# A decoder layer on one core: the last token group in two halves from its experts on

## The edit

The last group (g = 3) becomes two parts of 256 tokens from its experts on: 16 expert blocks of width 256 for each half in place of 16 of width 512, and the second norm, the FFN and the third norm of each half by themselves. The FFN's relu of these two parts (pieces 12 to 19) is done by VectorE in place of ScalarE. `x2_h` and `x2_l` get a second buffer. The FFN's products of the last two parts use the PSUM banks 1, 2, 1, 2, 4, 1, 2, 4. The last norm is shared between ScalarE and VectorE by one tile each. The table `AT` has new values in every line; the three dummy matmuls that stood at u = 281 stand at u = 442.

```diff
-    "o_evac": (74, 135, 199, 265),
+    "o_evac": (65, 136, 200, 265, 328),
-    "z2": (84, 148, 204, 283),
+    "z2": (76, 150, 241, 283, 335),
-    "norm2": (93, 157, 216, 290),
+    "norm2": (85, 172, 256, 295, 359),
-    "f_first": (109, 127, 141, 163, 178, 191, 205, 221, 237, 240, 255, 264, 292, 294, 298, 301),
+    "f_first": (118, 122, 141, 164, 193, 206, 211, 253, 269, 289, 293, 309, 318, 341, 348, 361, 372, 376, 410, 415),
-    "f_frac": (115, 131, 144, 159, 179, 195, 214, 224, 243, 252, 261, 270, 293, 299, 300, 305),
+    "f_frac": (120, 141, 166, 180, 188, 205, 225, 260, 280, 295, 303, 318, 322, 348, 350, 367, 396, 397, 429, 442),
-    "f_mix": (126, 135, 154, 170, 188, 202, 216, 233, 247, 260, 263, 285, 296, 300, 304, 308),
+    "f_mix": (126, 163, 184, 191, 196, 219, 250, 264, 288, 300, 309, 330, 333, 352, 363, 389, 401, 431, 454, 466),
-    "f_relu": (124, 140, 150, 172, 188, 204, 219, 235, 247, 260, 269, 278, 297, 301, 305, 309),
+    "f_relu": (129, 184, 195, 198, 211, 236, 244, 274, 288, 325, 328, 332, 346, 367, 367, 398, 424, 453, 467, 473),
-    "f_second": (134, 150, 166, 182, 198, 215, 232, 246, 268, 271, 277, 289, 299, 303, 307, 313),
+    "f_second": (172, 200, 206, 208, 260, 269, 290, 291, 322, 339, 352, 359, 382, 398, 412, 414, 441, 460, 471, 497),
-    "consts": (37,),
+    "consts": (1,),
+    "rest": (442,),
...
-    PARTS = tuple((g, 0, TG) for g in range(G))
-    MOE = tuple((g, 0, TG) for g in range(G))
+    PARTS = ((0, 0, TG), (1, 0, TG), (2, 0, TG), (3, 0, TH), (3, TH, TG))
+    MOE = PARTS
-    FW = FB * len(PARTS)
+    FW = FB * (len(PARTS) - 2)
...
-        x2_h, x2_l = sb("x2_h", [P, GT], F32R), sb("x2_l", [P, GT], F32R)
+        x2_h, x2_l = ([sb(f"x2_{n}{i}", [P, GT], F32R)[:, :] for i in range(2)] for n in "hl")
...
-        F_BANK = (1, 2) * (FW // 2 - 2) + (1, 2, 4, 1)
+        F_BANK = (1, 2) * (FW // 2) + (1, 2, 1, 2, 4, 1, 2, 4)
...
+        RELU_DVE = (12, 13, 14, 15, 16, 17, 18, 19)
...
+            def f_relu(m):
+                f = m % FB
+                dve.wait_ge(S["mix"], m + 1)
+                dve.wait_ge(S["fout"], piece_free(AR, m) + 1)
+                ts(piece(act_f, m), f_cols(turn, m), fc[:, 3 * FB + f:3 * FB + f + 1], 0.0, ALU.add, ALU.max) \
+                    .then_inc(S["relud"], 1)
...
                 for p in due("norm3", u):
                     normalise(fin[PARTS[p][0] % 2], 2, p, S["res"],
-                              tiles_of(p) if p < NP - 1 else tiles_of(p)[:TH])
+                              tiles_of(p) if p < NP - 1 else tiles_of(p)[:TH // 2])
```

More of the change, by code:

```diff
@@ L37 @@
 AT = {
[L38 to L52, removed]
-    "o_evac": (74, 135, 199, 265),
-    "o_turn": (83, 151, 210, 268),
@@ L55 @@
-    "z2": (84, 148, 204, 283),
-    "stats2": (84, 151, 206, 283),
-    "var2": (85, 152, 213, 285),
-    "rstd2": (87, 146, 205, 298),
-    "norm2": (93, 157, 216, 290),
-    "x2_turn": (102, 169, 229, 287),
-    "x2_high": (93, 161, 223, 282),
-    "x2_low": (99, 168, 232, 293),
-    "f_first": (109, 127, 141, 163, 178, 191, 205, 221, 237, 240, 255, 264, 292, 294, 298, 301),
-    "f_whole": (110, 122, 142, 157, 174, 189, 206, 222, 236, 238, 250, 264, 291, 295, 299, 304),
-    "f_frac": (115, 131, 144, 159, 179, 195, 214, 224, 243, 252, 261, 270, 293, 299, 300, 305),
@@ L66 @@
-    "f_sine": (115, 134, 146, 165, 181, 197, 212, 226, 245, 248, 260, 273, 294, 298, 302, 306),
-    "f_mix": (126, 135, 154, 170, 188, 202, 216, 233, 247, 260, 263, 285, 296, 300, 304, 308),
-    "f_relu": (124, 140, 150, 172, 188, 204, 219, 235, 247, 260, 269, 278, 297, 301, 305, 309),
-    "f_second": (134, 150, 166, 182, 198, 215, 232, 246, 268, 271, 277, 289, 299, 303, 307, 313),
[L70 to L81, removed]
-    "consts": (37,),
-    "w1_low": (49,),
+    "mul_ue": (7, 53, 96),
+    "mul_uo": (20, 26, 83),
+    "mul_ve": (22, 48, 112),
+    "mul_vo": (21, 72, 114),
+    "inverse": (29, 86, 119),
+    "gelu": (22, 77, 117),
@@ new lines @@
+    "z1": (28, 88, 120),
+    "stats1": (37, 89, 121),
+    "var1": (37, 111, 122),
+    "rstd1": (34, 103, 120),
+    "norm1a": (36, 104, 143),
+    "norm1b": (37, 110, 140),
+    "xt_turn": (49, 120, 154),
+    "xt_high": (46, 120, 168),
+    "xt_low": (55, 121, 180),
+    "o_evac": (65, 136, 200, 265, 328),
+    "o_turn": (83, 151, 237, 271, 340),
+    "z2": (76, 150, 241, 283, 335),
+    "stats2": (78, 150, 246, 290, 347),
+    "var2": (81, 171, 247, 290, 350),
+    "rstd2": (77, 162, 247, 282, 397),
@@ new lines @@
+    "norm2": (85, 172, 256, 295, 359),
+    "x2_turn": (92, 187, 262, 301, 363),
+    "x2_high": (96, 186, 257, 301, 366),
+    "x2_low": (99, 188, 262, 308, 376),
+    "f_first": (118, 122, 141, 164, 193, 206, 211, 253, 269, 289, 293, 309, 318, 341, 348, 361, 372, 376, 410, 415),
+    "f_whole": (116, 136, 140, 164, 186, 202, 208, 255, 271, 285, 288, 301, 316, 334, 336, 358, 375, 384, 407, 423),
+    "f_frac": (120, 141, 166, 180, 188, 205, 225, 260, 280, 295, 303, 318, 322, 348, 350, 367, 396, 397, 429, 442),
@@ new lines @@
+    "f_sine": (121, 149, 171, 187, 191, 210, 225, 263, 281, 292, 301, 317, 325, 343, 349, 367, 387, 414, 436, 438),
+    "f_mix": (126, 163, 184, 191, 196, 219, 250, 264, 288, 300, 309, 330, 333, 352, 363, 389, 401, 431, 454, 466),
+    "f_relu": (129, 184, 195, 198, 211, 236, 244, 274, 288, 325, 328, 332, 346, 367, 367, 398, 424, 453, 467, 473),
+    "f_second": (172, 200, 206, 208, 260, 269, 290, 291, 322, 339, 352, 359, 382, 398, 412, 414, 441, 460, 471, 497),
+    "y_evac": (205, 298, 354, 466, 513),
@@ new lines @@
+    "out_turn": (223, 317, 367, 466, 560),
+    "z3": (223, 321, 387, 504, 579),
+    "stats3": (233, 327, 407, 529, 596),
+    "var3": (277, 333, 490, 534, 623),
+    "rstd3": (279, 387, 422, 557, 670),
+    "norm3": (287, 388, 587, 599, 676),
+    "mask": (2, 13, 22, 24, 32, 33, 41, 48, 50, 66, 68, 70),
+    "spread": (13, 24, 29, 38, 48),
+    "spread_copy": (10, 14, 28, 36, 49),
+    "sum": (3, 32, 51, 78),
+    "rows": (19, 39, 67, 76),
+    "consts": (1,),
+    "w1_low": (46,),
+    "rest": (442,),
@@ L210, in o_part @@
         def o_part(p):
-            return cut(o_ps, p)
+            return o_ps[:, 0:(PARTS[p][2] - PARTS[p][1]) * P]
         def y_cut(p):
@@ L226, in s4d_moe_ffn_decoder @@
         bc_ps = [bank[:, 1, :], bank[:, 2, :], bank[:, 2, :], bank[:, 2, :]] + [y_ps] * 4
-        REST = {281: 3}
+        REST = (3,)
         names = (
@@ L246, in s4d_moe_ffn_decoder @@
             "oev ot z2 stats2 var2 rstd2 xn2 x2t x2h x2l "
-            "fin whole frac sine mix relu fout "
+            "fin whole frac sine mix relu relud fout "
             "yev yt z3 stats3 var3 rstd3 res resd")
@@ L301, in tiles_in @@
             return range(TG) if k == 0 else tiles_of(p)
-        FIRST = {stage: G - len(at) for stage, at in AT.items() if len(at) < G and stage not in ("consts", "w1_low")}
+        FIRST = {stage: G - len(at) for stage, at in AT.items() if len(at) < G and stage not in ("consts", "w1_low", "rest")}
         FIRST.update({"mask": MR, "spread": 3, "spread_copy": 3})
@@ L308, in due, with relus @@
             return [i + FIRST.get(stage, 0) for i, at in enumerate(AT[stage]) if at == u]
+        RELU_DVE = (12, 13, 14, 15, 16, 17, 18, 19)
+        def relus(m, dve):
+            return sum((k in RELU_DVE) == dve for k in range(m + 1))
         LAST = max(max(at) for at in AT.values())
@@ L499, in _ @@
                     low(t)
-                if u in AT["w1_low"]:
+                for _ in due("w1_low", u):
                     weight_low(2, w1_l, w1_raw, w1_h, range(1))
@@ L651, in _ @@
                     act.wait_ge(S["x2t"], p + 1)
-                    if p >= 1:
-                        act.wait_ge(S["fin"], FB * PARTS[p][0])
-                    av(cut(x2_h, p), cut(turn_ps(p), p), ACT.Copy).then_inc(S["x2h"], 1)
+                    if p >= 2:
+                        act.wait_ge(S["fin"], FB * (PARTS[p][0] - 1))
+                    av(cut(x2_h[PARTS[p][0] % 2], p), cut(turn_ps(p), p), ACT.Copy).then_inc(S["x2h"], 1)
                 for m in due("f_relu", u):
-                    f_relu(m)
+                    if m not in RELU_DVE:
+                        f_relu(m)
                 for m in due("f_sine", u):
@@ L889, in f_frac @@
                 if m >= FB:
-                    dve.wait_ge(S["relu"], min(m - FB, FW - FB + m % FB) + 1)
+                    before = min(m - FB, FW - FB + m % FB)
+                    dve.wait_ge(S["relud" if before in RELU_DVE else "relu"], relus(before, before in RELU_DVE))
                 stt(f_cols(turn, m), f_ps(m), 0.1 * INV_TWO_PI, piece(whole, m), ALU.mult, ALU.subtract) \
                     .then_inc(S["frac"], 1)
+            def f_relu(m):
[4 more added lines that the diff above has]
+                    .then_inc(S["relud"], 1)
             def f_mix(m):
@@ L906, in _ @@
                     gate_mask(n)
-                if u in AT["consts"]:
+                for _ in due("consts", u):
```

(26 more changed lines are left out.)

## The program it belongs to

```python
x = layernorm(x + gelu(causal_conv(x, K)))          # K: the S4D kernel, by FFT
# experts: proj_in (8, 256, 128), proj_out (8, 128, 256), gates from ctx and itok
h = relu(einsum('edi,bsi->bsed', proj_in, x))
o = einsum('eid,bsed->bsei', proj_out, h)
x = layernorm(x + einsum('bsei,bse->bsi', o, gate))
# FFN, 128 -> 512 -> 128
hidden = x @ W1 + b1
q = hidden + (cos(theta)*w_real + sin(theta)*w_imag) * w_imag*sin(theta + hidden*0.1) * 0.1
x = layernorm(x + relu(q) @ W2 + b2)
```

## Where the time went without the edit

| what | value |
|---|---|
| median of 3 runs | 200.12 us (198.78 to 200.12) |
| profiled execution: its own time, its span | 199.72 us, 198.0 us |
| PE (TensorE matmul) busy | 170.0 us, 86% |
| DVE (VectorE) busy | 154.8 us, 78% |
| POOL (GpSimd) busy | 130.9 us, 66% |
| ACT (ScalarE) busy | 114.1 us, 58% |

### One profiled run, no edit

How to read it: one execution, slowest core, us unless ns; L and a number is a source line. 1 busy time by engine, 2 the same in 40 slices (tenths; PEclk the granted TensorE clock), 3 DMA queues, 4 the chain that set the end, 5 groups by cost and what they waited for, 6 DMA issues and landing times.

```text
span 198.0 us, 2433 instructions
## 1 busy us (share of the span) xinstructions
PE 170.0 (86%) x675; PEld 109.1 (55%) x675; DVE 154.8 (78%) x357; ACT 114.1 (58%) x202; POOL 130.9 (66%) x137
## 2 busy tenths in 40 slices
PE   0696799889999999798999999999998999876720
PEld 0342535456548475564787786777876778443200
DVE  7899797379869989999686689759599868937641
ACT  5659522344543745223986734976755887587731
POOL 7799483887753999973989576867955985300202
PEclk9999757999999999999999999999999999999795
DMA  3993000007503300399993000000001000010011
GB/s 93 337 417 122 2 0 0 2 2 130 85 0 119 96 3 3 84 136 149 247 161 79 0 0 0 3 0 3 0 0 53 5 0 0 0 53 0 2 53 53
DMA packets 5501, 12.33 MB, mean 62 GB/s; under 512 B 472, under 2 KB 600, under 8 KB 5232
## 3 DMA queue, kind: packets, MB, share of 16 engines
q1 hardware_dynamic: 5488, 12.18, 24.6%
HBM read 11.09 MB, written 1.10 MB: 62 GB/s over the span
## 4 chain that ended last, share of the span: by engine, by line
PE 57%; DVE 18%; ACT 11%; issue 8%; POOL 4%; ACTq 0%; POOLq 0%; DVEq 0%
PE bank L1035 12%; PE bank L1039 11%; PE bank L1036 11%; PE bank L995 5%; PE bank L1014 4%; PE bank L1128 3%; DVE scr L883 3%; PE bank L964 3%; PE bank L975 3%; POOL hb_l L483 2%; PE bank L1043 2%; ACT tbuf L534 2%; DVE uv L792 2%; POOL rs L472 2%; DVE tbuf L792 2%
## 5 line engine op out<-in xcount | busy, mean ns | idle before, releaser
L483 POOL TENSOR_TENSOR hb_l<-scr,hb_h 128x512 fp32r<-128x512 f32 x64 | 86.7, 1375 | 23.4 <-ACT hb_h L601 23.1
L601 ACT ACTIVATE hb_h<-scr 128x512 fp32r<-128x512 f32 x64 | 39.5, 626 | 34.0 <-DVE scr L883 33.7
L883 DVE SCALAR_TENSOR_TENSOR scr<-bank,gbuf 128x512 f32<-128x512 f32 x64 | 43.0, 683 | 9.8 <-PE bank L1039 7.9
L1035 PE MATMUL bank<-xt_h,win_h 128*128 128x512 f32 x64 | 29.9, 467 | 1.4 <-DVE scr L883 0.8
L472 POOL TENSOR_TENSOR rs<-ve,nhalf 128x4 f32<-128x4 f32 x11 | 11.4, 1041 | 29.1 <-DVE ve L812 27.9
L1039 PE MATMUL bank<-xt_l,win_h 128*128 128x512 f32 x64 | 25.3, 395 | 0.0
L1035 PE MATMUL bank<-hb_h,wout_h 128*128 128x512 f32 x64 | 25.1, 393 | 0.0
L1036 PE MATMUL bank<-xt_h,win_l 128*128 128x512 f32 x64 | 25.1, 392 | 0.0
L1039 PE MATMUL bank<-hb_l,wout_h 128*128 128x512 f32 x64 | 25.1, 391 | 0.0
L1036 PE MATMUL bank<-hb_h,wout_l 128*128 128x512 f32 x64 | 25.0, 390 | 0.0
L1128 PE MATMUL bank<-acts,w_sb 128*128 128x512 f32 x32 | 17.4, 635 | 3.0 <-ACT acts L627 3.0
(11 more groups left out here) (180 smaller groups left out, 294.5 us busy)
## 6 DMA issues: line engine op xcount, KB each, us to landing
gbuf<-gates SPq DMA_DIRECT2D x6, 1024.0 KB, 12.3
xs<-in_x_dram SPq DMA_DIRECT2D x2, 512.0 KB, 5.9
gbuf<-in_w_in_dram SPq DMA_DIRECT2D x1, 1024.0 KB, 9.4
gbuf<-in_w_out_dram SPq DMA_DIRECT2D x1, 1024.0 KB, 12.7
out_dram<-scr SPq DMA_DIRECT2D x4, 256.0 KB, 2.5
gbuf<-in_gate_id_dram SPq DMA_DIRECT2D x1, 512.0 KB, 10.0
gbuf<-in_gate_w_dram SPq DMA_DIRECT2D x1, 512.0 KB, 10.8
scr<-in_w_dram SPq DMA_DIRECT2D x1, 256.0 KB, 11.8
```

What stands on the lines that cost most here:

```text
L483: tt(hb_l[:, n % RING, w], gated[n % RING][:, w], hb_h[:, n % RING, w].bitcast(F32), ALU.subtract) \
L601: av(hb_h[:, n % RING, w], gated[n % RING][:, w], ACT.Copy).then_inc(S["hi"], 1)
L883: stt(gated[n % RING][:, w], h_ps[n % HR][:, w], 0.0, gate_g[g % NGB][:, e * GT + a * P:e * GT + b * P], ALU.max, ALU.mult).then_inc(S["ga ...
L1035: mm(dst, wh, vh, start=first, stop=False)
```

## Timing with the edit

The edit saved 2.6% of the run time.

The changed kernel takes 194.56 us (median, 193.93 to 194.7) against 199.45 us of the kernel before in the same comparison. The ratio is 0.9737, 95% interval 0.9697 to 0.9776. The profiled execution took 194.64 us, its span is 192.9 us (before: 199.72 and 198.0).

What follows compares the result with a forecast made beforehand. TensorE was taken to bound the kernel until about 169 us, then one dependent chain for 29 us. The tail's 8.5 us less, against 2 us of stalls, gave net 6.5: 200.1 to 193.6; predicted 193.5, range 187.5 to 199.5.

Steps and rivals of the forecast that it cites:

- the main mechanism: Behind the last expert product: halved pieces let the first half's norm and FFN overlap the second half, 8.5 us less.
- The three terms of the gain: Three stretches behind the last expert product: 8.5 to 5.5 us, 10.2 to about 7, 10.3 to about 8.
- the first term: Evacuation, second norm and turns until the FFN's first rounding: forecast to shrink from 8.5 to 5.5 us.
- the others: FFN pieces until the last second product, 10.2 to about 7 us; third norm and store, 10.3 to about 8.
- The relu: In the last group's FFN, relu leaves ScalarE; VectorE then carries three passes a piece, about 1.1 to 1.2 us.
- The price in the experts: Sixteen more expert blocks, with extra VectorE work, GpSimd's halved passes and a shorter lag: 2 us of stalls.
- TensorE itself should hardly lose: In the half-wide expert blocks, weight loads hide behind even shorter matmuls; four 128-column turns with loads take 0.60 us.
- nothing for the new order elsewhere, since TensorE has little idle time to win there: Outside the last group's tail, the new instruction order was counted as neither gain nor loss.
- The other side: Half blocks stall TensorE 0.3 us each over 32, tail shrinks by only 5 us: ends at 205; slower 0.09.

## Looking back

### Why the prediction was right, and where not

The prediction was 193.5 us, range 187.5 to 199.5; measured were 194.56. The direction and the main mechanism held, and the size nearly: I forecast 6.5 us less, reckoned from 200.1 us, and measured were 4.9 less, from 199.45. One step, that the order counts for nothing, did not hold.

- **Main cause.** The gain is the stretch from the evacuation behind the last expert product (ScalarE's copy of the experts' sum out of PSUM) to the end. It takes 29.0 us before and 20.1 us after, as 256 tokens are left in it where there were 512, and as the first half's FFN pieces fill the gaps of the second half's norm. VectorE was busy 13.0 of 18.7 us in its first two thirds before and 12.5 of 13.0 us after. Three kernels with the group split from its experts on and the relu on VectorE had 20.1 to 20.2 us there; they have the same order for the last group and three different ones ahead of it.
- **Does it need the split from the experts on?** That is argued and not fully shown. A kernel split only behind the experts had 28.2 us from the experts' end, of which 7.3 us were the first half alone, and took 207.79 us; one with both halves evacuated at once had 35.1 us and took 206.85 us. Both orders had waits of their own, and a well-laid one was not tried. The smaller parts of the change (second buffers, PSUM banks, the place of the dummy matmuls, the last norm by one tile on each engine) were not taken apart either.
- **The three terms of the gain.** I forecast 8.5 to 5.5 us for evacuation, norm and turns (transposes of 128 columns on TensorE), 10.2 to 7 for the FFN pieces, 10.3 to 8 for the third norm and the store. Measured: 6.5, 6.5 and 7.3 us. The sum is right, 20.3 for 20.5 us, but it is in part luck: the first term was 1.0 us too low, the others 0.5 and 0.7 us too high.
- **The relu.** I counted it as leaving ScalarE and as a third pass of each piece on VectorE, and gave it no price of its own. It is worth over half of the gain: with the relu of the half pieces put back on ScalarE the kernel took 197.75 us, a ratio of 0.9901 to the kernel before instead of 0.9737. TensorE then waited 1.67 and 0.96 us for relus, its granted clock fell from 1.00 to 0.50, and the products up to 186.9 us ran at that.
- **The price in the experts.** I took 2 us; the experts end 3.8 us later. But TensorE has done more by then than before: a second product of 0.86 us, half a first product of 0.36 us, and four turns of some 0.35 us. That is work moved out of the tail, 1.6 us, and not lost. The price proper is 2.2 us, close to my 2 us, though made up otherwise. "TensorE itself should hardly lose" was a little too good: starts stand 0.120 us apart for 256 columns and 0.227 for 512, which is 1.3 us over the group. The remaining 0.9 us are, for the most part, idle time of TensorE: from the second group's evacuation to the experts' end 1.8 us, for 1.2 us before.
- **The step that failed: "nothing for the new order elsewhere, since TensorE has little idle time to win there".** For the head it holds: the second group is evacuated at 108.1 to 109.9 us with the new order and at 108.4 to 109.9 with the old. But the question was also what the split costs without the new order. With the split and the relu, but the old order up to the third group, scaled to the half blocks (expert blocks of 256 tokens), the kernel took 197.93 us, a ratio of 0.9914: 3.5 us of the gain, two thirds of it, are gone. Nearly all of that is one wait of TensorE: 2.3 us for a norm on VectorE, where the changed kernel waits 0.6 us, and then a granted clock that is 0.91 on average over 19.9 us instead of 1.00. With that norm placed worse, its power on GpSimd standing 16 steps ahead of the variance on VectorE that it needs, the kernel took 199.70 us and the whole gain was gone. So the 2 us for stalls held only under an order that was laid for half blocks. These are two ways to scale the old order; what the best one in its style would do is open.
- **The other side.** I named as the strongest way to a slower kernel that the lag of four blocks between a first and its second product, half as long in time, would stall TensorE 0.3 us at most of the 32 half blocks. It did not: in the changed kernel TensorE stood idle for 0.0 us before the 32 half-wide products that use GpSimd's low part. No run varied the lag itself. The large waits in the kernels with the scaled old order (GpSimd 4.5 us behind a variance, TensorE 2.1 us behind GpSimd and 2.3 us behind a norm) come from where single operations stand, and not from the lag.

### What to carry to other kernels

Where a pipeline ends in a chain that only the last tile walks, try halving the last tile from as early as the halves can overlap, here from the experts on, and count the gain as idle time filled on the engine that will be full afterwards, not as work saved. Halving also halves the time that lies between two places of an order counted in blocks. Two scaled copies of the old order lost 3.5 us and all of the gain here, so budget for laying the order anew. On an engine that takes its stream in order, look for each small instruction that waits for another engine's result, and put it behind that result; here misplacing one norm stood for 2.0 of the 5.2 us that the change could bring, part of it in TensorE's clock behind the wait. When a variant loses more than its wait is long, look at the granted clock behind the wait before looking for a second cause.

### What the runs showed of the hardware

A wait on TensorE costs more than its length. With the old order scaled to half blocks a wait of 2.09 us was followed by 3.5 us at a granted clock of 0.53, and with the norm moved a wait of 2.27 us by a stretch of 3 us at 0.51, close to the lower level of 1.2 GHz, in which half-wide matmuls stood 0.21 us apart where they are 0.12 apart otherwise. With the relu on ScalarE two waits, 1.67 and 0.96 us within 2.5 us, came before 2 us at 0.50.

VectorE's normalisation of 128 x 128 elements within the on-chip buffer goes more than twice as slowly beside a busy GpSimd. The line's four instructions in the split kernel with the old order and the moved norm (durations are minimum, median and maximum in ns):

```profile
L825 DVE TENSOR_SCALAR ppow<-ppow,mv,rs x4: 334/750/759, 151.0 to 153.0; 128x128 f32<-128x128 f32 x4
```

Those of about 750 ns ran while GpSimd made low parts of expert blocks (150.89 to 152.98 us), the one of 334 ns began when those were done. The same four in the kernel before, beside GpSimd's 512-wide low parts:

```profile
L818 DVE TENSOR_SCALAR ppow<-ppow,mv,rs x4: 335/1315/1327, 147.4 to 151.2; 128x128 f32<-128x128 f32 x4
...
147.38 3.79 POOL L483 TENSOR_TENSOR hb_l<-scr,hb_h 128x512 fp32r<-128x512 f32 x3
```

So the slow ones last about as long as one instruction of GpSimd beside them: 750 ns beside 256-wide ones of 743 ns, 1315 ns beside 512-wide ones of some 1260 ns. The Trainium skill, in "Advanced Engine Details and Errata", section VectorE Performance Modes, says that the second Vector SBUF port is shared with GpSimd, so that its instructions and the two-port ones of VectorE block each other. The trace agrees, 750 against 334 ns; that these instructions use two ports is not shown by a run. It makes the price of such a norm depend on what the order puts beside it: in the changed kernel, where three of the four began before GpSimd's next low part (at 152.12 us), they took 1.52 us together, and 2.36 us in the kernel whose TensorE then waited 2.3 us for them.
